# W1 signs made before the threshold on GpSimd; W2 quantised by two ScalarE Sign passes and a VectorE min/max

## What was changed

GpSimd makes the signs (0.5 or -0.5) of all 16 W1 chunks as they arrive, and nothing else for the weights. ScalarE sums all ten parts of W1 and keeps the absolute values, as f32, in the memory of the hidden layer's high and low parts, which are written later. VectorE's two W1 sums go. ScalarE makes Sign(w - threshold) and Sign(w + threshold) of each W2 chunk, in a ring of four, and VectorE combines them, all in f16, as min(max(first, 0), second). Two W2 chunks instead of four are quantised before the convolution's sums, and the moves of group 0 on ScalarE come after the last Sign pass.

```diff
 W2_PARTS = (4, 4, 4, 2, 2)
-DVE_PARTS = ((6, 8), (3, 4))
+W2_DVE_PARTS = (3, 4)
 MM1_BANKS = 4
 MM2_BANKS = 2
 H32_RING = 4
-NEG_RING = 6
-SIGNED_PARTS = 2
-W1_SIGNED = sum(W1_PARTS[:SIGNED_PARTS])
+SIDE_RING = 4
+SIGN_SIZE = 0.5
 WARM_UP = (28, 14, 6)
...
-        h_hi = sb("h_hi", [P, CF, G], F16)
-        h_lo = sb("h_lo", [P, CF, G], F16)
+        h_parts = sb("h_parts", [P, CF, 2, G], F16)
+        h_hi, h_lo = h_parts[:, :, 0, :], h_parts[:, :, 1, :]
...
-        neg = sb("neg", [P, NEG_RING, D], F16)
+        above = sb("above", [P, SIDE_RING, D], F16)
...
+        w1_sizes = h_parts[:, :, :, :].rearrange("p c s g -> p (c s g)").bitcast(F32)
...
-            def find_negative(w, c, raw, ready):
-                n = neg_number(w, c)
-                if n >= NEG_RING:
-                    pool.wait_ge(*neg_used(n - NEG_RING))
-                nc.gpsimd.tensor_scalar(neg[:, n % NEG_RING, :], raw[:, c, :], thr[:, w, 1:2], None,
-                                        ALU.is_lt).then_inc(ready, 1)
-            for j in range(SIGNED_PARTS):
+            for j, (f, n) in enumerate(zip(W1_FIRST, W1_PARTS)):
                 pool.wait_ge(w1_loaded[j], DMA)
-                for c in range(W1_FIRST[j], W1_FIRST[j] + W1_PARTS[j]):
-                    nc.gpsimd.tensor_scalar(w1_q[:, c, :], w1_raw[:, c, :], 0.0, 0.5, ALU.is_ge,
+                for c in range(f, f + n):
+                    nc.gpsimd.tensor_scalar(w1_q[:, c, :], w1_raw[:, c, :], 0.0, SIGN_SIZE, ALU.is_ge,
                                             ALU.subtract).then_inc(w1_signs_made, 1)
-            pool.wait_ge(thr_ready[0], 2)
-            for c in range(W1_SIGNED, CF):
-                find_negative(0, c, w1_raw, w1_neg_ready)
-            pool.wait_ge(thr_ready[1], 2)
-            for c in range(CF):
-                find_negative(1, c, w2_raw, w2_neg_ready)
...
             def abs_sum_w1(j):
+                f, n = W1_FIRST[j], W1_PARTS[j]
                 act.wait_ge(w1_loaded[j], DMA)
-                nc.scalar.activation(flat(h32 if j < SIGNED_PARTS else w1_q, j, W1_PARTS), flat(w1_raw, j, W1_PARTS),
-                                     ACT.Abs, accum_out=wsum[:, 0, j:j + 1]).then_inc(abs_summed[0], 1)
+                sizes = w1_sizes[:, f * D:(f + n) * D]
+                nc.scalar.activation(sizes, flat(w1_raw, f, n), ACT.Abs,
+                                     accum_out=wsum[:, 0, j:j + 1]).then_inc(abs_summed[0], 1)
             def abs_sum_w2(j):
                 act.wait_ge(w2_loaded[j], DMA)
-                nc.scalar.activation(flat(w2_q, j, W2_PARTS), flat(w2_raw, j, W2_PARTS), ACT.Abs,
-                                     accum_out=wsum[:, 1, j:j + 1]).then_inc(abs_summed[1], 1)
+                nc.scalar.activation(flat(w2_q, W2_FIRST[j], W2_PARTS[j]), flat(w2_raw, W2_FIRST[j], W2_PARTS[j]),
+                                     ACT.Abs, accum_out=wsum[:, 1, j:j + 1]).then_inc(abs_summed[1], 1)
+            def side_w2(c):
+                if c == 0:
+                    act.wait_ge(thr_ready[1], 2)
+                    for j in range(len(W2_PARTS)):
+                        act.wait_ge(w2_loaded[j], DMA)
+                if c >= SIDE_RING:
+                    act.wait_ge(w2_quant, c + 1 - SIDE_RING)
+                nc.scalar.activation(above[:, c % SIDE_RING, :], w2_raw[:, c, :], ACT.Sign, bias=thr[:, 1, 1:2])
+                nc.scalar.activation(w2_q[:, c, :], w2_raw[:, c, :], ACT.Sign, bias=thr[:, 1, 0:1]).then_inc(
+                    w2_sides_made, 1)
...
-                if j not in DVE_PARTS[0]:
-                    abs_sum_w1(j)
+                abs_sum_w1(j)
...
+                if c >= CF - 2:
+                    side_w2(c - (CF - 2))
+            for c in range(2, CF):
+                side_w2(c)
+                if c == 7:
+                    root(0, T, 2 * T, 3 * T + 1)
+                if c == 12:
+                    root(1, T, 2 * T, 4 * T + 1)
             for t in range(T):
                 move(0, t)
-            root(0, T, 2 * T, 3 * T + 1)
-            root(1, T, 2 * T, 4 * T + 1)
...
-            def quantise_first_half():
-                dve.wait_ge(w1_signs_made, 1)
-                nc.vector.scalar_tensor_tensor(w1_q[:, 0, 0:DH], h32[:, 0, 0:DH], thr[:, 0, 0:1], w1_q[:, 0, 0:DH],
-                                               ALU.is_gt, ALU.mult).then_inc(w1_half_quant, 1)
-            def quantise_w1(c):
-                if c < W1_SIGNED:
-                    dve.wait_ge(w1_signs_made, c + 1)
-                    lo = DH if c == 0 else 0
-                    nc.vector.scalar_tensor_tensor(w1_q[:, c, lo:], h32[:, c, lo:], thr[:, 0, 0:1], w1_q[:, c, lo:],
-                                                   ALU.is_gt, ALU.mult).then_inc(w1_quant, 1)
-                    return
-                dve.wait_ge(w1_neg_ready, c + 1 - W1_SIGNED)
-                nc.vector.scalar_tensor_tensor(w1_q[:, c, :], w1_raw[:, c, :], thr[:, 0, 0:1],
-                                               neg[:, neg_number(0, c) % NEG_RING, :], ALU.is_gt, ALU.subtract).then_inc(w1_quant, 1)
+            def abs_sum_w2(part):
+                first, count = W2_FIRST[part], W2_PARTS[part]
+                dve.wait_ge(w2_loaded[part], DMA)
+                nc.vector.tensor_reduce(wsum[:, 1, part:part + 1], w2_raw[:, first:first + count, :].rearrange(
+                    "p c d -> p (c d)"), AX.X, ALU.add, apply_absolute_value=True).then_inc(w2_dve_abs_summed, 1)
+            def quantise_w1(c, part=slice(0, D)):
+                dve.wait_ge(w1_signs_made, c + 1)
+                sizes = w1_sizes[:, c * D:(c + 1) * D]
+                return nc.vector.scalar_tensor_tensor(w1_q[:, c, part], sizes[:, part], thr[:, 0, 0:1],
+                                                      w1_q[:, c, part], ALU.is_gt, ALU.mult)
             def quantise_w2(c):
-                dve.wait_ge(w2_neg_ready, c + 1)
-                below = neg[:, neg_number(1, c) % NEG_RING, :]
-                nc.vector.scalar_tensor_tensor(w2_q[:, c, :], w2_raw[:, c, :], thr[:, 1, 0:1], below, ALU.is_gt,
-                                               ALU.subtract).then_inc(w2_quant, 1)
+                dve.wait_ge(w2_sides_made, c + 1)
+                nc.vector.scalar_tensor_tensor(w2_q[:, c, :], above[:, c % SIDE_RING, :], 0.0, w2_q[:, c, :], ALU.max,
+                                               ALU.min).then_inc(w2_quant, 1)
...
-            for part in DVE_PARTS[0]:
-                abs_sum(0, part, w1_raw, W1_PARTS, w1_loaded)
...
-            quantise_first_half()
-            for c in range(WQ_LEAD):
-                quantise_w1(c)
-                if c == 0:
-                    minus_threshold(0)
+            quantise_w1(0, slice(0, DH)).then_inc(w1_half_quant, 1)
+            quantise_w1(0, slice(DH, D)).then_inc(w1_quant, 1)
+            for c in range(1, WQ_LEAD):
+                quantise_w1(c).then_inc(w1_quant, 1)
...
-                if c >= CF - 4:
-                    more_w2(1)
+            more_w2(2)
...
-                if t < 2:
-                    more_w2(1)
+                more_w2(1)
...
-                for n, j in enumerate(W1_SUM_ORDER):
-                    by_dve = len([d for d in DVE_PARTS[0] if d < j])
-                    if j in DVE_PARTS[0]:
-                        pe.wait_ge(dve_abs_summed[0], by_dve + 1)
-                    else:
-                        pe.wait_ge(abs_summed[0], j + 1 - by_dve)
-                    last = nc.tensor.matmul(po[0][:, 0:1], ones[:, :], wsum[:, 0, j:j + 1], start=(n == 0),
-                                            stop=(n == len(W1_SUM_ORDER) - 1))
+                for j in range(len(W1_PARTS)):
+                    pe.wait_ge(abs_summed[0], j + 1)
+                    last = nc.tensor.matmul(po[0][:, 0:1], ones[:, :], wsum[:, 0, j:j + 1], start=(j == 0),
+                                            stop=(j == len(W1_PARTS) - 1))
...
```

More of the change, by code:

```diff
@@ L46 @@
 H32_RING = 4
-NEG_RING = 6
-SIGNED_PARTS = 2
-W1_SIGNED = sum(W1_PARTS[:SIGNED_PARTS])
+SIDE_RING = 4
+SIGN_SIZE = 0.5
 WARM_UP = (28, 14, 6)
-W1_SUM_ORDER = (0, 1, 2, 3, 4, 5, 6, 7, 9, 8)
 TILE_ORDER = (2, 3, 0, 1)
@@ L169, in xattn_ffn_program @@
         abs_summed = [sem("w1_abs_summed"), sem("w2_abs_summed")]
-        dve_abs_summed = [sem("w1_dve_abs_summed"), sem("w2_dve_abs_summed")]
+        w2_dve_abs_summed = sem("w2_dve_abs_summed")
         w1_signs_made = sem("w1_signs_made")
@@ L174, in xattn_ffn_program @@
         thr_ready = [sem("w1_thr_ready"), sem("w2_thr_ready")]
-        w1_neg_ready = sem("w1_neg_ready")
-        w2_neg_ready = sem("w2_neg_ready")
+        w2_sides_made = sem("w2_sides_made")
         w1_half_quant = sem("w1_half_quant")
@@ L206, in xattn_ffn_program @@
         W1_FIRST, W2_FIRST = firsts(W1_PARTS), firsts(W2_PARTS)
[L207 to L215, removed]
         block = stack.enter_context(nc.Block())
@@ L308, in root, with flat @@
                     std_ready, 1)
-            def flat(weights, part, parts):
```

(24 more changed lines are left out.)

## What the kernel has to compute

```python
def quantize(W):
    gamma = jnp.mean(jnp.abs(W))
    return jnp.clip(jnp.round(W / (gamma + 1e-5)), -1.0, 1.0)

def ffn(x, W1, b1, W2, b2):
    h = jax.nn.relu(jnp.einsum('bsd,fd->bsf', x, quantize(W1)) + b1)
    return jnp.einsum('bsf,df->bsd', h, quantize(W2)) + b2

# x (4, 2048, 512); ctx (4, 77, 512); W1 (2048, 512); W2 (512, 2048); conv_w (4, 512, 512)
# xattn_memory: the rows of layernorm(x) as a memory with a short and a low half, both moved up;
# the last low rows come from a convolution of rate 4, the last short rows are ctx
x = x + xattn_memory(ctx, layernorm(x), conv_w, conv_b)
return x + ffn(layernorm(x), W1, b1, W2, b2)
```

## Baseline

| what | value |
|---|---|
| time, median of 3 | 158.83 us (158.38 to 159.0) |
| span of the profiled execution, slowest core (core 5) | 156.7 us |
| spans of the 8 cores | 151.7 to 156.7 us |
| busy: TensorE, VectorE | 133.7 us (85%), 110.4 us (70%) |
| busy: GpSimd, ScalarE | 69.0 us (44%), 65.5 us (42%) |
| layer 1 of group 0 starts, of group 1 starts | 30.31 us, 98.23 us |
| GpSimd's 16 W2 comparisons | 58.08 us to 85.26 us |

### One profiled run, no edit

How to read it: one execution, slowest core, us unless ns; L and a number is a source line. 1 busy time by engine, 2 the same in 40 slices (tenths; PEclk the granted TensorE clock), 3 DMA queues, 4 the chain that set the end, 5 groups by cost and what they waited for, 6 DMA issues and landing times.

```text
span 156.7 us, 1881 instructions; the slowest of 8 cores (151.7 to 156.7 us)
## 1 busy us (share of the span) xinstructions
PE 133.7 (85%) x690; PEld 67.1 (43%) x690; DVE 110.4 (70%) x208; ACT 65.5 (42%) x110; POOL 69.0 (44%) x49
## 2 busy tenths in 40 slices
PE   0007559999999999799987989999999999999993
PEld 0005358734444442244432345444444444444582
DVE  0379299588889996999899996787788766520110
ACT  3001878139995999300000024777767730000000
POOL 3000980199999619999997000000000000499000
PEclk9999956879999999999999999999999999999999
DMA  5999999999997706000000000000000000003811
GB/s 148 200 295 297 321 290 380 322 297 297 304 405 280 274 15 253 4 0 0 0 0 4 0 0 0 0 2 4 0 0 0 0 0 0 4 0 142 274 52 67
DMA packets 5530, 19.32 MB, mean 123 GB/s; under 512 B 753, under 2 KB 1009, under 8 KB 4626
## 3 DMA queue, kind: packets, MB, share of 16 engines
q1 hardware_dynamic: 5522, 19.22, 38.5%
HBM read 17.12 MB, written 2.10 MB: 123 GB/s over the span
## 4 chain that ended last, share of the span: by engine, by line
PE 49%; DVE 27%; DMA 9%; ACT 8%; SPq 2%; issue 2%; POOL 2%; DVEq 0%
PE ph L721 21%; PE po L747 13%; DMA w_raw<-w 9%; DVE w_q L495 8%; DVE bn L408 4%; DVE h_lo L501 4%; PE po L815 3%; DVE w_q L488 3%; ACT w_q L323 2%; PE ph L697 2%; PE ps L692 2%; ACT h_hi L350 2%; ACT h L354 2%; PE ph L734 2%; PE ps L815 2%
## 5 line engine op out<-in xcount | busy, mean ns | idle before, releaser
L275 POOL TENSOR_SCALAR neg<-w_raw,thr 128x512 f16<-128x512 f32 x28 | 50.1, 1807 | 12.1 <-DVE thr L464 12.1
L721 PE MATMUL ph<-xt_hi,w_q 128*128 128x512 f16 x128 | 49.4, 386 | 0.1
L721 PE MATMUL ph<-xt_lo,w_q 128*128 128x512 f16 x128 | 49.3, 385 | 0.0
L294 POOL TENSOR_TENSOR x<-x,b_all 128x512 f32<-128x512 f32 x8 | 9.8, 1266 | 50.2 <-DVE b_all L657 50.2
L501 DVE TENSOR_TENSOR h_lo<-h,h_hi 128x512 f16<-128x512 f32 x32 | 22.8, 715 | 9.0 <-ACT h L354 9.0
L350 ACT ACTIVATE h_hi<-ph,b_s 128x512 f16<-128x512 f32 x32 | 22.4, 701 | 13.9 <-PE ph L721 13.9
L354 ACT ACTIVATE h<-ph,b_s 128x512 f32<-128x512 f32 x32 | 22.4, 700 | 0.0
L721 PEld LDWEIGHTS ph<-xt_hi,w_q 128*128 128x128 f16 x128 | 12.7, 99 | 16.2 <-issue 1.4
L692 PE MATMUL ps<-ident 128*128 128x256 f16 x48 | 8.3, 348 | 12.7 <-DVE x L442 12.7
L721 PEld LDWEIGHTS ph<-xt_lo,w_q 128*128 128x128 f16 x128 | 12.6, 99 | 15.1 <-issue 0.8
L747 PE MATMUL po<-w_q,h_hi 128*128 128x512 f16 x48 | 18.2, 379 | 0.0
(11 more groups left out here) (82 smaller groups left out, 158.6 us busy)
## 6 DMA issues: line engine op xcount, KB each, us to landing
w_raw<-w SPq DMA_DIRECT2D x8, 512.0 KB, 14.8
w_raw<-conv_w SPq DMA_DIRECT2D x4, 1024.0 KB, 8.2
w_raw<-w SPq DMA_DIRECT2D x3, 1024.0 KB, 19.6
xs<-memory_rows SPq DMA_DIRECT2D x4, 512.0 KB, 14.3
x<-x_rows SPq DMA_DIRECT2D x4, 512.0 KB, 16.3
out_rows<-x SPq DMA_DIRECT2D x7, 256.0 KB, 2.7
w_raw<-w SPq DMA_DIRECT2D x4, 256.0 KB, 16.7
conv_rows<-window_rows SPq DMA_DIRECT2D x1, 256.0 KB, 15.9
```

Of the source, the lines that this page charges most:

```text
L275: nc.gpsimd.tensor_scalar(neg[:, n % NEG_RING, :], raw[:, c, :], thr[:, w, 1:2], None, ALU.is_lt).then_inc(ready, 1)
L294: nc.gpsimd.tensor_tensor(x1[:, g, t, :], x1[:, g, t, :], b2_all[:, :], ALU.add).then_inc(x1_biased, 1)
L721: last = nc.tensor.matmul(z_bank(g, c)[:, :], w1_q[:, c, k * P:(k + 1) * P], part[:, k, :], start=(k == 0 and part is xt_hi), stop=(k == C ...
```

## Measured

The kernel now needs 1.3% less time.

The changed kernel takes 156.45 us (median of 4, 156.25 to 157.62) against 158.69 us for the kernel before beside it: ratio 0.9874, 95% interval 0.9835 to 0.9914, so 2.0 us faster by the ratio (1.3%) and 2.2 us by the medians. A second session gave 157.07 us against 159.30 us, ratio 0.9854 (0.9811 to 0.9897), 2.3 us by the ratio.

What follows compares the result with a forecast made beforehand. TensorE was taken to set the end from 30.3 us, with 3.9 us of waits on others. With 0.5 us lost at the start and 1.7 us won, 158.8 - 1.2 = 157.6 us, 80% range 155.9 to 159.6.

Steps and rivals of the forecast that it cites:

- Bound and ceiling: From layer 1's start at 30.3 us TensorE sets the end, busy but for waits; at most 3.9 us can be won.
- Price of the pass: VectorE's W2 quantising pass, 1.18 us beside GpSimd, should take about 0.6 us each with GpSimd idle.
- Third W2 chunk late by 0.9 us: With two passes, not four, ahead of the conv sums, the third chunk comes late and costs TensorE 0.9 us.
- The mis-sized term: TensorE's 3.9 us of waits on W2 chunks, conv weights and the second group's normalised rows: 1.7 us back net.
- VectorE's chain between the conv sums and the rows 1.6 us shorter: Eleven shorter quantising passes instead of nine between conv sums and normalised rows: about 1.6 us saved.
- the sums 1.6 us sooner: With only two W2 passes ahead of them instead of four, the conv sums start 1.6 us sooner.
- ScalarE keeps up, and the moves behind its Sign passes use up its slack: ScalarE needs 1.2 us per W2 chunk against TensorE's 1.7 us; moves use its slack before the second group's transposes.
- Start, 0.5 us lost: Before W1's threshold: two 0.62 us sums move to ScalarE, mostly hidden; 0.4 us lost, plus 0.1 us for first quantising.
- Slower through Sign and Sqrt reloading a table: On ScalarE, each Sign/Sqrt change might reload a table, making TensorE wait longer: about 160.3 us; chance of slower 0.21.

## Afterwards

### Why the prediction was right in direction and too small in size

The prediction was 157.6 us, 1.2 us under the kernel before; measured are 2.2 us by the medians of each of two sessions. The kernel gained because VectorE no longer has to quantise W2 beside a busy GpSimd: TensorE, which sets the end in layer 2 of group 0, then waits 0.7 us for W2 chunks instead of 2.0 us, and no longer 0.9 us for group 1's rows. That stage went from 33.2 to 30.8 us. With GpSimd given 16 comparisons again whose output nobody reads, the stage took 33.9 us and the time was 1.1% over the kernel before. Short passes were not enough by themselves: with four W2 chunks instead of two signed and quantised ahead of the convolution's sums, the stage took 31.3 us, TensorE waited 0.7 to 0.8 us ahead of it for ScalarE's copy of the conv rows, and only 0.7 us of the gain was left.

- **Bound and ceiling: right.** It said that TensorE sets the end but for 3.9 us of waits on others, so that no more could be won. With the new way of quantising W2 alone the stage took 30.7 us and the kernel 156.70 against 159.34 us; with the new way for W1 alone it took 33.2 us and the kernel 159.89 us (0.4% slower). The net gain lies in the waits of that stage, all in the W2 half. On the cores at full clock the list of waits was one short: TensorE also waited 0.4 us for a chunk of W1 in layer 1, and there the W1 half shortened the layer from 28.9 to 29.1 us to 28.3 to 28.7 us.
- **Price of the pass: right.** It counted 0.6 us for every W2 pass once GpSimd is idle. A pass now starts 0.60 us before the next instruction (76.93 and 77.53 us), against 1.10 us before (78.47 and 79.57 us). The mechanism is wider than it was put: with GpSimd kept busy the f16 pass took 0.68 us and the add beside it 1.18 us, where before it was 1.17 and 0.74 us. Beside GpSimd the pair goes in step with one comparison of 1.7 to 1.8 us, whichever pass of it is the long one. The Trainium skill, "SBUF — State Buffer", section "SBUF: two separate sides", says that a VectorE instruction with two SBUF inputs and a GpSimd one that reads SBUF take a port pair in turn, each for its whole length. The trace agrees on which passes can be long: both have two SBUF inputs, and the statistics passes, with one, took 0.68 to 0.69 us with GpSimd idle and busy. It does not show each engine blocked for the other's whole length: from 69 to 77 us of the kernel before GpSimd was busy for 8.00 us and VectorE for 7.54 us, and in each pair one pass with two SBUF inputs stayed at 0.68 to 0.74 us.
- **Third W2 chunk late by 0.9 us, as only two are quantised early: right.** TensorE waited 0.7 to 1.0 us for it.
- **The mis-sized term: "Of 3.9 us of waits I expect 1.7 us back net."** The stage gave back 2.4 us (33.2 to 30.8 us, 30.7 us in the second session). By the waits, 2.0 + 0.9 us became 0.7 us, 2.2 us back. Of the 2.2 us that it left standing, 1.0 us (conv weights) and 0.9 us (third chunk) are accounted for and 0.3 us is not; nothing of that 0.3 us was seen. It had VectorE's chain between the conv sums and the rows 1.6 us shorter and the sums 1.6 us sooner. The chain shortened from 23.4 us (66.86 to 90.28 us) to 21.2 us (66.74 to 87.97 us), and against the first layer-2 matmul the sums began 1.8 us sooner (1.88 us behind it before, 66.86 less 64.98 us, and 0.14 us after, 66.74 less 66.60 us). The rows so came 3.9 us sooner, more than the 0.9 us that TensorE had waited for them.
- **ScalarE keeps up, and the moves behind its Sign passes use up its slack: right.** In the changed kernel TensorE waits for neither. With W2's passes four ahead instead of two, TensorE waited 1.2 us for group 1's low parts, behind the 2.55 us of moves, and the kernel took 158.54 against 159.34 us.
- **Start, 0.5 us lost, as 1.6 us of slack behind ScalarE's last sum hides most of 1.2 us: too small, and the slack was read on one core.** Over the cores the threshold came 0.6 to 0.8 us later after VectorE's last low part (2.5 us before, 3.1 and 3.3 us after). The 1.6 us held on a core whose clock was reduced (0.83); such cores lost 0.4 us. On the four cores at full clock it was 0.7 to 0.8 us, and they lost 0.9 us. With the two sums back on VectorE the threshold came 2.6 us after the low part, so 0.5 us of the mean is theirs. The kernel took 156.70 us so against 157.07 us, a difference inside the intervals.
- **Slower through Sign and Sqrt reloading a table: did not happen.** A Sqrt at 86.82 us is followed by a Sign at 87.02 us, 0.20 us later, with no load between; the whole trace of this core has one table load, at 0.73 us, and so has that of the kernel before, at 0.72 us. The Trainium skill, "ScalarE: Activation LUTs", section "Table sets: the hidden batching unit", says that functions of one set share one load and that cheap functions (it names relu, copy, identity and abs) are in every set; the trace agrees, and here Sign ran beside Sqrt without a load too.

```profile
86.82 0.30 ACT L281 ACTIVATE std<-mv,eps 128x4 f32<-128x4 f32 x1 [5.30 <-DVE mv L404]
87.02 0.70 ACT L308 ACTIVATE above<-w_raw,thr 128x512 f16<-128x512 f32 x1
```

The ledger closes when it is kept by clock. From the last low part of x to the end, the cores at full clock took 128.4 us before and 126.4 us after, by the means, so 2.0 us less: 2.4 us won in layer 2 of group 0, 0.4 us won in layer 1, 0.9 us lost at the start. The other cores, with a reduced clock at the start or in layer 1, took 1.8 us less in the first profile of the changed kernel and 2.5 us less in the second; 2.4 us won and 0.4 us lost make 2.0 us, and the rest is within the scatter of their layer 1 (29.2 to 31.7 us after, 29.8 to 30.7 us before). So the time was better than forecast for two reasons, 0.7 us more won in layer 2 and, at full clock, 0.4 us in layer 1, and the start took 0.4 us of that back at full clock. Which cores get the reduced clock changed from execution to execution, and why is not shown.

### What to carry to other kernels

When VectorE and GpSimd work side by side, price VectorE's two-input passes by the pair: here two passes took 1.76 us beside GpSimd and 1.26 us without, whatever their own sizes. Moving GpSimd's share of an elementwise task to an idle ScalarE can pay, here with two passes of 0.61 us for what GpSimd did in one of 1.6 to 1.8 us, since it is VectorE that is freed. Look also at what stands behind the new work in ScalarE's order: four moves and one copy there were enough to take back most of the gain when the Sign passes came earlier. And read the slack of a stage on cores of both clocks: 1.6 us on the slowest core was 0.8 us on half of the cores.

### What the runs showed of the hardware that was not expected

Next to a GpSimd that compares tiles of 128x512 almost without a pause, it changed from kernel to kernel which of VectorE's two alternating passes was the long one: the quantising pass took 1.17 us and the add 0.74 us in the kernel before, but the add 1.18 us and the quantising pass 0.68 us with GpSimd kept busy in the changed kernel. The min/max pass with all operands in f16 advanced VectorE by 0.60 us (76.93 to 77.53 us), only 0.06 us less than the W1 pass with an f32 operand and GpSimd idle (0.66 us in the chain of waits); half the bytes did not halve it. GpSimd's comparison was itself longer beside two such passes (1.78 us) than beside one and a statistics pass (1.56 us).
